# Cross attention: units that follow each other across the rounds, one shift operation, sums and mask pieces on GpSimd

## The diff under test

The units of consecutive rounds follow each other in one sequence: in iterations 0 and 1 of a round TensorE, ScalarE and VectorE finish units 6 and 7 of the round before (unit numbers -2 and -1), and the last ones stand behind the loop. For that the first round is written out as code of its own ahead of the loop, which takes the other rounds in groups of 5 instead of 4. The running maximum becomes a table `shift` with a column for each round, and one operation per unit writes the new column, where four small operations worked before (`mnew`, `nb`, `dm`, `m_run`); `corr` and `rsum` have a column for each round too. `l_run` is updated once a round for all units on GpSimd, in two operations. GpSimd converts the mask in four pieces and splits each batch entry's context as soon as the value products of that entry in the round before are done.

```diff
@@ the loop over the rounds
-        GROUP = 4
+        GROUP = 5
         def taken(eng, step):
-            count = eng.value_load(live[0:1, NB + 1:NB + 2], min_val=0, max_val=NB)
-            with eng.Fori(0, NB // GROUP) as g:
+            count = eng.value_load(live[0:1, NB + 1:NB + 2], min_val=1, max_val=NB)
+            step(1)
+            with eng.Fori(0, (NB - 1) // GROUP) as g:
                 group = g * GROUP
-                with eng.If(count > group):
-                    with eng.Fori(1, GROUP + 1) as k:
+                with eng.If(count > group + 1):
+                    with eng.Fori(2, GROUP + 2) as k:
                         with eng.If(count > group + k - 1):
                             step(group + k)
@@ GpSimd
+                def mask_bias(r, q):
+                    if q == 0:
+                        pool.wait_ge(mblk_in, r * 16 + 16)
+                        apart(pool, T["waited"])
+                    pool.wait_ge(score_read, r * NT + (QT + q + 1 - NT))
+                    apart(pool, T["waited"])
+                    pool.tensor_scalar(bias[:, q], mask[:, q], BIG, -BIG, ALU.mult, ALU.add).then_inc(bias_ready, 1)
+
+                def context_split(r, s):
+                    pool.wait_ge(ctx_in[s], r * 16 + 16)
+                    pool.wait_ge(pv_ready, r * NT + (s + 1) * QT - NT)
+                    apart(pool, T["waited"])
+                    pool.tensor_copy(chi[:, s], raw[:, s]).then_inc(split[s], 1)
+                    pool.wait_ge(split[s], r * 2 + 1)
+                    pool.tensor_tensor(clo[:, s], raw[:, s], chi[:, s].bitcast(F32), ALU.subtract).then_inc(split[s], 1)
+
+                def weights_sum(r):
+                    pool.wait_ge(corr_ready, r * NT)
+                    pool.wait_ge(p_ready, r * NT)
+                    apart(pool, T["waited"])
+                    pool.tensor_tensor(l_run[:].unsqueeze(2), l_run[:].unsqueeze(2), corr[:, :, bass.ds(r - 1, 1)],
+                                       ALU.mult).then_inc(l_step, 1)
+                    pool.wait_ge(l_step, r * 2 - 1)
+                    apart(pool, T["waited"])
+                    pool.tensor_tensor(l_run[:].unsqueeze(2), l_run[:].unsqueeze(2), rsum[:, :, bass.ds(r - 1, 1)],
+                                       ALU.add).then_inc(l_step, 1)
...
                 def step(r):
-                    pool.wait_ge(mblk_in, r * 16 + 16)
-                    pool.wait_ge(score_read, r * NT)
-                    apart(pool, T["waited"])
-                    pool.tensor_scalar(bias[:], mask[:], BIG, -BIG, ALU.mult, ALU.add).then_inc(bias_ready, 1)
-                    for s in range(B):
-                        pool.wait_ge(ctx_in[s], r * 16 + 16)
-                        pool.wait_ge(pv_ready, r * NT)
...
+                    first = isinstance(r, int)
+                    mask_bias(r, 0)
+                    mask_bias(r, 1)
+                    context_split(r, 0)
+                    mask_bias(r, 2)
+                    mask_bias(r, 3)
+                    if not first:
+                        weights_sum(r)
+                    context_split(r, 1)
@@ TensorE (ScalarE and VectorE are changed in the same way)
                 def step(r):
-                    for u in range(NT + 2):
-                        if u < NT:
-                            score(r, u)
+                    first = isinstance(r, int)
+                    for u in range(NT):
+                        score(r, u)
                         for k in TURNS.get(u, ()):
                             turn(r + k[0], *k[1:])
-                        if 1 <= u <= NT:
+                        if u >= 1 or not first:
                             turn_probs(r, u - 1)
-                        if u >= 2:
+                        if u >= 2 or not first:
                             value(r, u - 2)
...
-                taken(pe, step)
+                count = taken(pe, step)
+                turn_probs(count + 1, -1)
+                value(count + 1, -2)
+                value(count + 1, -1)
@@ ScalarE
                 def probs(r, u):
-                    act.wait_ge(nb_ready, r * 2 * NT + 2 * u + 2)
-                    if u == 0:
-                        act.wait_ge(acc_done, r * NT)
-                        act.wait_ge(l_done, r * NT)
-                    act.activation(p[:, u % 2], p[:, u % 2], ACT.Exp, bias=nb[:, u:u + 1], scale=1.0,
-                                   accum_out=rsum[:, u:u + 1]).then_inc(p_ready, 1)
-                    act.activation(corr[:, u:u + 1], dm[:, u:u + 1], ACT.Exp).then_inc(corr_ready, 1)
+                    act.wait_ge(shift_ready, r * NT + u + 1)
+                    act.activation(p[:, u % 2], p[:, u % 2], ACT.Exp, bias=shift[:, u, bass.ds(r, 1)], scale=1.0,
+                                   accum_out=rsum[:, u, bass.ds(r, 1)]).then_inc(p_ready, 1)
+                    act.activation(corr[:, u, bass.ds(r, 1)], shift[:, u, bass.ds(r - 1, 1)], ACT.Exp,
+                                   bias=shift[:, u, bass.ds(r, 1)], scale=-1.0).then_inc(corr_ready, 1)
@@ VectorE
                 def row_max(r, u):
-                    if u == 0:
-                        dve.wait_ge(bias_ready, r + 1)
-                        dve.wait_ge(corr_ready, r * NT)
+                    if u < QT:
+                        dve.wait_ge(bias_ready, r * QT + u + 1 - QT)
...
-                    dve.scalar_tensor_tensor(out=mnew[:, u:u + 1], in0=rmax[:, u:u + 1], scalar=c[:, u:u + 1],
-                                             in1=m_run[:, u:u + 1], op0=ALU.add, op1=ALU.max).then_inc(m_step, 1)
-                    dve.wait_ge(m_step, r * 2 * NT + 2 * u + 1)
-                    dve.tensor_tensor(nb[:, u:u + 1], c[:, u:u + 1], mnew[:, u:u + 1], ALU.subtract).then_inc(nb_ready, 1)
-                    dve.tensor_tensor(dm[:, u:u + 1], m_run[:, u:u + 1], mnew[:, u:u + 1],
-                                      ALU.subtract).then_inc(nb_ready, 1)
-                    dve.wait_ge(nb_ready, r * 2 * NT + 2 * u + 2)
-                    dve.tensor_copy(m_run[:, u:u + 1], mnew[:, u:u + 1]).then_inc(m_step, 1)
+                    dve.tensor_scalar(shift[:, u, bass.ds(r, 1)], rmax[:, u:u + 1], -1.0, shift[:, u, bass.ds(r - 1, 1)],
+                                      ALU.mult, ALU.min).then_inc(shift_ready, 1)
...
                 def accumulate(r, u):
+                    back = r if u >= 0 else r - 1
                     dve.wait_ge(corr_ready, r * NT + u + 1)
-                    dve.wait_ge(p_ready, r * NT + u + 1)
-                    dve.scalar_tensor_tensor(out=l_run[:, u:u + 1], in0=l_run[:, u:u + 1], scalar=corr[:, u:u + 1],
-                                             in1=rsum[:, u:u + 1], op0=ALU.mult, op1=ALU.add).then_inc(l_done, 1)
                     dve.wait_ge(pv_ready, r * NT + u + 1)
```

More of the change, by code:

```diff
@@ L266, in _ @@
                 link(dve.tensor_reduce(total[:], act_f[:], AX.X, ALU.add))
+                link(dve.tensor_scalar(total[:], total[:], 1.0, None, ALU.max))
                 link(dve.tensor_tensor(grid[:], rank[:].unsqueeze(1).to_broadcast([P, NB, NB]),
@@ L362, in cross_attention @@
         pTlo = m.sb("probsT_lo", [P, 2, KB], F32R)
-        rmax, mnew, nb, dm = (m.sb(n, [P, NT]) for n in ("rmax", "mnew", "nb", "dm"))
-        corr, rsum = m.sb("corr", [P, NT]), m.sb("rsum", [P, NT])
+        rmax = m.sb("rmax", [P, NT])
+        shift, corr, rsum = (m.sb(n, [P, NT, NB + 1]) for n in ("shift", "corr", "rsum"))
         ctx_in = [m.sem(f"ctx_in{s}") for s in range(B)]
@@ L371, in cross_attention @@
         score_ready, score_read = m.sem("score_ready"), m.sem("score_read")
-        state_set = m.sem("state_set")
-        m_step, nb_ready = m.sem("m_step"), m.sem("nb_ready")
+        state_set, shift_ready = m.sem("state_set"), m.sem("shift_ready")
         p_ready, corr_ready = m.sem("p_ready"), m.sem("corr_ready")
         pt_ready, pthi_ready, ptlo_ready = m.sem("pt_ready"), m.sem("pt_hi_ready"), m.sem("pt_lo_ready")
-        pv_ready, acc_done, l_done = m.sem("pv_ready"), m.sem("acc_done"), m.sem("l_done")
+        pv_ready, acc_done, l_step = m.sem("pv_ready"), m.sem("acc_done"), m.sem("l_step")
         SCORE, PT, PV, TURN = 0, 2, 4, 6
         TURNS = {1: ((0, 1, 0), (0, 1, 1)), 2: ((0, 1, 2), (0, 1, 3)), 5: ((1, 0, 0), (1, 0, 1)), 6: ((1, 0, 2), (1, 0, 3))}
-        GROUP = 4
+        GROUP = 5
         def taken(eng, step):
-            count = eng.value_load(live[0:1, NB + 1:NB + 2], min_val=0, max_val=NB)
-            with eng.Fori(0, NB // GROUP) as g:
+            count = eng.value_load(live[0:1, NB + 1:NB + 2], min_val=1, max_val=NB)
+            step(1)
+            with eng.Fori(0, (NB - 1) // GROUP) as g:
                 group = g * GROUP
-                with eng.If(count > group):
-                    with eng.Fori(1, GROUP + 1) as k:
+                with eng.If(count > group + 1):
+                    with eng.Fori(2, GROUP + 2) as k:
                         with eng.If(count > group + k - 1):
```

(67 more changed lines are left out.)

## What the kernel has to compute

```python
q = jnp.einsum('bsd,de->bse', query, Wq) + bq
k = jnp.einsum('bsd,de->bse', key, Wk) + bk
v = jnp.einsum('bsd,de->bse', value, Wv) + bv
scores = jnp.einsum('bqd,bkd->bqk', q, k) / jnp.sqrt(jnp.asarray(dk, q.dtype))
scores = jnp.where(mask, scores, jnp.asarray(-jnp.inf, scores.dtype))
attn = jax.nn.softmax(scores, axis=-1)
return jnp.einsum('bqk,bkd->bqd', attn, v)
```

## The kernel as it stood

| | |
|---|---|
| time before, median of 3 (lowest to highest) | 1014.37 us (1012.88 to 1016.6) |
| the profiled execution: time, span | 1014.53 us, 1012.7 us |
| PE busy | 894.1 us (88%) |
| DVE busy | 533.2 us (53%) |
| ACT busy | 245.1 us (24%) |
| POOL busy | 271.5 us (27%) |
| mean granted TensorE clock | 0.934 of full speed |
| row maxima of the cross attention (L586) | 32, from 111.7 to 336.8 us |
| value products (L502) | 32 of 12 matmuls, from 124.5 to 345.5 us |

### Profiler output for the unedited kernel

One profiled execution on the slowest core, in us unless ns is written; L12 is line 12 of the kernel. 1 busy time (PEld: TensorE's weight loads), 2 busy tenths in 40 slices (PEclk: granted clock), 3 DMA queues, 4 the chain that ended last, 5 costly groups with the idle time before them and its releaser, 6 DMA issues. The chain is left out here.

```text
span 1012.7 us, 13639 instructions
## 1 busy us (share of the span) xinstructions
PE 894.1 (88%) x4736; PEld 749.5 (74%) x4736; DVE 533.2 (53%) x1158; ACT 245.1 (24%) x516; POOL 271.5 (27%) x210
## 2 busy tenths in 40 slices
PE   3496797998979899589998588999999999989997
PEld 2376686776868685465564468999999999967786
DVE  5971456557565473455661678322222222247787
ACT  2120321323222323535656132000000000032322
POOL 0601504105050200052323302343434343103333
PEclk9796799899989999759999697999999999999999
DMA  8032210202011000544540301122222220000001
GB/s 315 7 135 75 75 38 20 74 0 93 0 52 41 1 1 0 130 100 96 112 111 3 99 28 42 42 59 65 61 63 63 62 65 18 0 1 1 22 22 41
DMA packets 49734, 56.58 MB, mean 56 GB/s; under 512 B 5536, under 2 KB 34080, under 8 KB 49184
## 3 DMA queue, kind: packets, MB, share of 16 engines
q1 hardware_dynamic: 47648, 55.89, 18.8%
q0 software_dynamic: 2048, 0.20, 0.2%
HBM read 41.20 MB, written 2.10 MB: 43 GB/s over the span
## 5 line engine op out<-in xcount | busy, mean ns | idle before, releaser
L1343 DVE SCALAR_TENSOR_TENSOR acc<-ps,w,acc 128x384 f32<-128x384 f32 x128 | 78.7, 618 | 180.6 <-PE ps L1420 180.6
L1070 DVE CUSTOM_DVE_ANT_0 ps<-ps,tri 128x128 f32<-128x128 f32 (+3 forms) x128 | 62.4, 506 | 53.5 <-PE ps L937 53.3
L1420 PE MATMUL ps<-expert_hi,xn3T_hi 128*128 128x384 f32 x256 | 87.4, 341 | 0.0
L1420 PE MATMUL ps<-expert_hi,xn3T_lo 128*128 128x384 f32 x256 | 87.2, 341 | 0.0
L1420 PE MATMUL ps<-expert_lo,xn3T_hi 128*128 128x384 f32 x256 | 87.1, 340 | 0.0
L1420 PE MATMUL ps<-Wv_hi,xn3T_hi 128*128 128x384 f32 x256 | 85.6, 334 | 0.0
L1420 PE MATMUL ps<-Wv_hi,xn3T_lo 128*128 128x384 f32 x256 | 85.6, 334 | 0.0
L1420 PE MATMUL ps<-Wv_lo,xn3T_hi 128*128 128x384 f32 x256 | 85.6, 334 | 0.0
L1634 DVE SCALAR_TENSOR_TENSOR x<-ps,w,x 128x512 f32<-128x512 f32 x96 | 68.3, 749 | 19.5 <-PE ps L1539 19.5
L937 PE MATMUL ps<-k,q 96*128 96x128 f32 (+3 forms) x128 | 54.6, 440 | 16.7 <-DMA k<-kT_hi 9.9
L1549 ACT COPY qkT<-ps 128x512 f32<-128x512 f32 x4 | 2.2, 594 | 261.1 <-PE ps L1490 261.1
(11 more groups left out here) (316 smaller groups left out, 2203.0 us busy)
## 6 DMA issues: line engine op xcount, KB each, us to landing
ctx_raw<-in_ctx_dram SPq DMA_DIRECT2D x10, 1024.0 KB, 5.4
mask_rows<-in_mask_dram SPq DMA_DIRECT2D x4, 1024.0 KB, 9.8
q<-qT_hi SPq DMA_DIRECT2D x32, 128.0 KB, 2.4
k<-kT_hi SPq DMA_DIRECT2D x32, 128.0 KB, 2.7
expert_raw<-in_qp_dram SPq DMA_DIRECT2D x16, 256.0 KB, 3.0
expert_raw<-in_kp_dram SPq DMA_DIRECT2D x16, 256.0 KB, 3.4
expert_raw<-in_vp_dram SPq DMA_DIRECT2D x16, 256.0 KB, 4.0
expert_out_raw<-in_op_dram SPq DMA_DIRECT2D x16, 256.0 KB, 4.3
```

Of the source, the lines that this page charges most:

```text
L1070: dve.tensor_tensor_reduce(out=ps[:, ROW + t % 2, 0:n], in0=ps[:, ROW + t % 2, 0:n], in1=tri[:, S - n:S], scale=1.0, scalar=LOWEST, op0=AL ...
L1343: dve.scalar_tensor_tensor(out=y[:, t], in0=ps[:, (t + 4) % 8, 0:Q3], scalar=w[:, t, bass.ds(r * 2 + (j - 2), 1)], in1=y[:, t], op0=ALU.mu ...
L1420: ins = pe.matmul(ps[:, (t + 4) % 8, 0:Q3], a[:, d, tile(t)], b[j][:, d], start=i == 0, stop=i == 3 * DC - 1)
```

## Timing with the edit

The kernel now needs 3.1% less time.

| | before | changed |
|---|---|---|
| median time | 1015.12 us (1012.88 to 1016.6) | 983.42 us (982.08 to 984.82) |
| the profiled execution: time, span | 1014.53 us, 1012.7 us | 982.08 us, 980.2 us |
| PE, DVE busy | 894.1 us, 533.2 us | 883.5 us, 485.0 us |
| mean granted TensorE clock | 0.934 | 0.941 |

The ratio is 0.969, with a 95% interval of 0.9665 to 0.9714.

What follows compares the result with a forecast made beforehand. TensorE was taken to bound the stage inside a round. About 25 us from removed round boundaries, less 5 us for held shifts, branches and tail, gave a 20 us gain: 994 us, range 986 to 1003.

Steps and rivals of the forecast that it cites:

- TensorE has no value products left and waits for the first weights: At round boundaries TensorE lacks work until weights arrive: 19.0 us in seven waits over the stage.
- inside that figure: Small operations taken from VectorE pay mainly at the boundary; their saving is counted within the about 25 us, not separately.
- The 25 us for the pipelining: Two old-round units run in the new round's first two iterations, removing nearly all boundary cost: at most 28, about 25 us.
- A round boundary costs 9.3 us: First row maxima of rounds 2 and 3 lie 60.7 us apart; eight units need 51.4 us.
- The first round's slow start stays: At the stage's start the first round keeps its slow start, so about 25 us is gained of at most 28 us.
- three boundaries counted: Between the four rounds, three boundaries are nearly all removed: at most 3 x 9.3 = 28 us.
- The new shift operation can be held the same way: VectorE's shift delayed beside GpSimd's mid-round work: six delays, one per later context split, against about 4 us slack; costs 3 us.
- Loop branches and the tail: Branches in an undrained pipeline, a separately coded first round and a tail behind skipped rounds cost an estimated 2 us.
- The way to the slower side: Holds and waits delay weights about 1 us in each of 32 units, ending at 1022 us; chance of slower 0.05.

## Looking back

### Why the prediction was wrong

The forecast was 994 us (986 to 1003); the kernel takes 983.42 us, 31.7 us less than before instead of 20.

The main cause of the outcome is that VectorE's small operations in the softmax shift no longer make TensorE wait for GpSimd's work. In the kernel before, `mnew` (`scalar_tensor_tensor`) and `nb` (`tensor_tensor`), both with two SBUF tensors as inputs, ended only when GpSimd's running context or mask operation ended. They took 2.95, 1.80 and 3.49 us at the start of a round, where 0.16 to 0.22 us is usual. The weights came late: TensorE idled before the first transposes of the weights for 4.5 us in each of rounds 2 to 4 and for 3.1 us in round 1, and after that its granted clock was lower, 0.86 on average from 238 to 250 us.

The change takes this away in two ways, and each alone gives most of the gain:

- The new shift is a `tensor_scalar` with one SBUF tensor and a column as its scalar, and is not held: all its 32 executions take 0.21 or 0.22 us, several of them beside a running context split. With this operation alone put into the kernel before, rounds still drained (each one finished before the next begins), it took 984.42 us, 30.6 us less than before. With the same arithmetic in a two-tensor form it took 1001.25 us. With the old operations kept and most of GpSimd's later context splits left out, it took 994.91 us.
- The pipelining gives TensorE other work while an operation is held. With the four old operations put back into the changed kernel it took 991.48 us, 23.5 us less than before; with the shift in its two-tensor form there it took 985.64 us.

The steps of the prediction, one by one:

- **"TensorE has no value products left and waits for the first weights"**, with the small operations priced at nothing beside it ("inside that figure"): the step that failed. The wait was there, but it needed a drained pipeline and held operations together, and the prediction took the first for the whole cause. With drained rounds and the unheld shift, round periods are 51.9 us, half a microsecond from the pipelined 51.4 us. At the start of round 2 there, the score of the second unit and the transposes of context keep TensorE busy until 166.41 us, and the exponentials of the first unit end at 166.26 us. The 25 us for the pipelining are near the 23.5 us that it gives with the old operations, but the operation put at nothing gives 30.6 us alone. The two gains overlap and do not add up.
- **"A round boundary costs 9.3 us"**: right in size. The two full boundaries of rounds 2 and 3 gave back 60.7 - 51.4 = 9.3 and 59.6 - 51.4 = 8.2 us.
- **"The first round's slow start stays", and three boundaries counted**: wrong for the same reason as the first point. The hold stands at the start of each of the four rounds, not between them. The first round's row maxima of units 0 to 2 took 123.70 - 111.66 = 12.0 us before and take 117.92 - 110.81 = 7.1 us now, and the last round, too, gave something back: with the shift alone it went from 58.4 to 52.0 us. In the changed kernel rounds 1 and 4 together take 102.7 us instead of 116.8 us. That is 14.1 us, where 25 - 2 x 9.3 = 6.4 us of the forecast were left for them. These 7.7 us and the 3 and 2 us of the next two points, less 1.1 us at the full boundaries, are the 11.7 us by which the forecast gain was too small, to 0.1 us.
- **"The new shift operation can be held the same way", 3 us off**: wrong. A two-tensor operation had been held, and the new operation has another form. The shift does suffer this in its two-tensor form, with 2.8 to 3.0 us in the middle of a pipelined round; rounds 2 and 3 then took 52.4 instead of 51.4 us and the kernel 985.64 us, 2.2 us more, so the size was near and the condition was not met. As it is written, no shift was held, and the deduction was for nothing.
- **Loop branches and the tail, 2 us off**: no run shows this term. Rounds 2 and 3 take the 51.4 us that eight units need. From the last row maximum to the next stage's first operation of VectorE it took 348.79 - 336.78 = 12.0 us before and takes 316.24 - 304.54 = 11.7 us now.
- **The way to the slower side**, holds of 1 us in every unit: it did not occur, as no shift was held. (Its 1022 us sets 32 us against a gain of 25 us; against the 20 us of the sum it would be 1026 us.)

The Trainium skill states the rule behind this on the page SBUF — State Buffer, section Who interferes with whom: a VectorE instruction with two SBUF inputs contends with a GpSimd instruction that reads SBUF, while one with at most one SBUF input, outside the 2-port modes, does not. The traces agree: beside a split the shift takes 2.81 us in its two-tensor form and 0.21 us with one tensor and a column.

One more thing differs between the drained and the pipelined kernels. With drained rounds ScalarE loads a table (`ACT_TABLE_LOAD`, 1.28 us) ahead of the first exponentials of every round, in round 3 of the kernel before at 236.54 us; the pipelined kernels do it once in this stage, ahead of the first round. It stood in the chain to the late weights, but it is not what made them late: with the shift alone it is still there in all four rounds, and the transposes of the weights do not wait.

What stays open: with the unheld shift, the 1.0 us that the rest of the change adds is inside the uncertainty of both times, so the mask pieces and the sums on GpSimd were not priced singly.

### What to carry to other kernels

When a one-column operation takes microseconds, put the GpSimd timeline beside it: if both end together, the operation is held, and idle time further down the chain has a cause there that the schedule alone does not show. Writing it in a form with one SBUF tensor and a column as the scalar can be worth as much as restructuring the loop; here either one did most of what both did, so their gains are not to be added. Before a schedule change is priced, ask what each wait would be if the operation ahead of it took its usual time.

### What the runs showed of the hardware

A column in SBUF as the scalar of a `tensor_scalar` does not make it a held operation (0.21 us beside a split of 4.60 us), while a second one-column tensor does (2.81 us). The row maximum, which reads one large SBUF tensor and PSUM, was not held either: 0.69 us beside the same split (143.52 us in the changed kernel). Nor was the update of `acc`, a `scalar_tensor_tensor` with one tensor in SBUF and one in PSUM: 0.74 us in the middle of a cast of 1.89 us, in the kernel in which a `scalar_tensor_tensor` with two SBUF tensors took 3.01 us. A held operation can be released between two GpSimd operations and the next one caught at once: at 234.49 us `mnew` ended with the split, and `nb`, which started at 234.52 us, waited out the cast that had begun at 234.42 us.
